# A deeper tile pipeline, shared tiles behind the experts, and a reordered start

**Trace summary.** One profiled execution on the slowest core, in us unless ns is written; L12 is line 12 of the kernel. 1 busy time (PEld: TensorE's weight loads), 2 busy tenths in 40 slices (PEclk: granted clock), 3 DMA queues, 4 the chain that ended last, 5 costly groups with the idle time before them and its releaser, 6 DMA issues.

```text
span 648.3 us, 9894 instructions
## 1 busy us (share of the span) xinstructions
PE 554.5 (86%) x3253; PEld 464.8 (72%) x3262; DVE 387.2 (60%) x653; ACT 286.8 (44%) x588; POOL 189.1 (29%) x304
## 2 busy tenths in 40 slices
PE   0699999997847667788498999999999999999993
PEld 0598898987622444455276899878988899878982
DVE  2547979775776779788435453584347552483314
ACT  2256666565216666688134324351244322352210
POOL 3253737321416458656650014000320010000000
PEclk9799999998675789899689899899999999899996
DMA  6643454436232322111252212220242120130100
GB/s 206 208 130 104 138 146 138 113 99 196 87 129 57 83 87 69 53 50 43 65 179 99 96 66 66 99 98 33 82 104 80 59 97 0 66 131 0 34 1 32
DMA packets 31356, 58.68 MB, mean 91 GB/s; under 512 B 7890, under 2 KB 19252, under 8 KB 31188
## 3 DMA queue, kind: packets, MB, share of 16 engines
q1 hardware_dynamic: 26916, 50.50, 24.2%
q0 software_dynamic: 2176, 5.52, 3.5%
q10 hardware_dynamic: 2224, 2.16, 1.0%
HBM read 52.39 MB, written 5.78 MB: 90 GB/s over the span
## 4 chain that ended last, share of the span: by engine, by line
PE 67%; DVE 14%; issue 8%; ACT 5%; POOL 3%; SPq 1%; DMA 1%; DVEq 0%; ACTq 0%; POOLq 0%
PE bank L779 21%; PE bank L751 15%; PE bank L758 7%; PE bank L594 6%; PE bank L569 4%; PE bank L700 4%; PE bank L806 2%; PE bank L789 2%; DVE hf L1359 2%; PE bank L719 2%; DVE wq L1124 1%; ACT g_sb L992 1%; PE bank L710 1%; PE bank L506 1%; POOL gat_first L1709 1%
## 5 line engine op out<-in xcount | busy, mean ns | idle before, releaser
L1465 DVE SCALAR_TENSOR_TENSOR ring_lo<-bank,ring_hi 128x512 fp32r<-128x512 f32 x96 | 66.1, 690 | 131.1 <-ACT ring_hi L1068 130.9
L1068 ACT ACTIVATE ring_hi<-bank 128x512 fp32r<-128x512 f32 x96 | 57.2, 598 | 170.2 <-PE bank L751 103.7
L751 PE MATMUL bank<-x_hi,sw 128*128 128x512 f32 x256 | 94.1, 414 | 1.4 <-DVE x_lo L1395 1.4
L779 PE MATMUL bank<-ring_hi,sw 128*128 128x512 f32 x256 | 91.4, 398 | 2.7 <-DVE nets L1404 2.3
L779 PEld LDWEIGHTS bank<-ring_hi,sw 128*128 128x128 f32 x256 | 48.9, 191 | 16.1 <-issue 5.1
L751 PEld LDWEIGHTS bank<-x_hi,sw 128*128 128x128 f32 x256 | 50.5, 197 | 13.5 <-DVE x_lo L1395 1.8
L1714 POOL TENSOR_TENSOR xs<-gat,bias_b 128x1024 f32 (+1 forms) x3 | 7.3, 2428 | 160.4 <-DVE gat L1354 160.4
L751 PE MATMUL bank<-x_lo,sw 128*128 128x512 f32 x128 | 52.6, 411 | 0.0
L779 PE MATMUL bank<-ring_lo,sw 128*128 128x512 f32 x128 | 50.8, 397 | 0.0
L1459 DVE TENSOR_TENSOR tw_lo<-raw,tw_hi 128x1024 fp32r<-128x1024 f32 x32 | 39.2, 1224 | 7.4 <-ACT tw_hi L1062 7.1
L594 PE MATMUL bank<-w_hi,h_hi 128*128 128x288 f32 x128 | 38.5, 301 | 0.0
(11 more groups left out here) (263 smaller groups left out, 1449.6 us busy)
## 6 DMA issues: line engine op xcount, KB each, us to landing
raw<-in_wi SPq DMA_DIRECT2D x16, 512.0 KB, 3.3
raw<-in_wo SPq DMA_DIRECT2D x16, 512.0 KB, 3.5
w_raw<-in_gT SPq DMA_DIRECT2D x10, 512.0 KB, 4.1
w_odd<-in_gT SPq DMA_DIRECT2D x8, 512.0 KB, 4.5
raw<-in_sw SPq DMA_DIRECT2D x8, 512.0 KB, 3.5
w_raw<-in_dT SPq DMA_DIRECT2D x5, 512.0 KB, 3.3
y_d<-ys SPq DMA_DIRECT2D x20, 128.0 KB, 1.7
x_raw<-in_xT SPq DMA_DIRECT2D x4, 512.0 KB, 6.5
```

The lines of the kernel that those rows point to most:

```text
L751: last = mm(out[:, :], w[:, k, fs], x[:, k, :], start=m == 0, stop=m == len(seq) - 1)
L779: last = mm(bank[AC[m]][:, cs], w[:, f, ms], x[:, cs], start=f == 0 and t == 0 and b != 1, stop=f == KF - 1 and t == 2, skip_group_check=True)
L1068: fn(ring[st % 3][0][:, :], bank[HB[st % 3]][:, :], ACT.Relu).then_inc(q.h4h, 1)
L1465: stt(lo[:, :], bank[HB[st % 3]][:, :], 0.0, hi[:, :].bitcast(F32), ALU.max, ALU.subtract).then_inc(q.h4l, 1)
```

**Timings so far.**

| what | value |
|---|---|
| time, median of 3 runs | 648.79 us (647.71 to 651.04) |
| profiled execution: its own time, its span | 650.01 us, 648.3 us |
| mean granted TensorE clock | 0.92 of full speed |
| busy share TensorE matmul, VectorE, ScalarE, GpSimd | 86%, 60%, 44%, 29% |
| chain that ended last, TensorE's share | 67% |

**Reference program.**

```python
x = x + attn_ref(cond_ref(x, ids, ...))     # LoRA block, then a quantised mixture of experts
x = x + ffn_ref(cond2_ref(x, types, ...))   # three dense nets mixed by a gate, then a Fourier filter
...
def bit_mlp(x, gate_proj_w, down_proj_w):
    gy = bitlinear(x, gate_proj_w)          # x is normed and rounded to 8 bits, w to -1, 0, 1
    gate, y = jnp.split(gy, 2, axis=-1)
    return bitlinear(jax.nn.silu(gate) * y, down_proj_w)
...
shared_out = bit_mlp(x_flat, shared_gate_w, shared_down_w)
for e in range(E):                          # top 2 of 8 experts, 320 rows each at most
    ...
    expert_out = bit_mlp(x_flat, expert_gate_w[e], expert_down_w[e])
    routed = routed + w_keep[:, None] * expert_out
return (routed + shared_out).reshape(B, S, H)
```

**Patch.** The pipeline's lags grow by one to three steps; the shared tiles are split 4 and 12 instead of 8 and 8; GpSimd's chain takes four tiles at a time; half of the first eight row gathers stand before the last chain; four of eight weight splits of the dense nets now stand inside the pipeline instead of six. At the start the ids are read first, the loads stand on the queues of SyncE, ScalarE and GpSimd, the first weight is split in halves, and the main products of the first two column blocks stand ahead of the low-rank product.

```diff
-NF = NT // 2
+NF = TP
-HS = 6
+HS = 8
+GROUP = 4
+QS = 3
...
-    FLIP, CUT, TURN, DOWN, OUT = 1, 5, 6, 7, 8
+    FLIP, CUT, TURN, DOWN, OUT = 2, 8, 9, 10, 11
...
-    SPLIT_AT = (3, 5, 7, 9, 11, 13)
-    CLIP_AT = (15, 17, 19)
+    SPLIT_AT = (1, 3, 5, 7)
+    CLIP_AT = (2, 4, 6)
...
-    LAST_AT = (2, 3)
-    COMBINE_AT = 40
+    LAST_AT = (0, 1, 3, 4)
+    COMBINE_AT = (39, 40, 43, 44)
...
-        x_load(0)
-        for b in range(2):
-            sp.dma_start(a_raw[:, b, :, R:R2], a["ca1"]).then_inc(q.ca_in, 16)
         first = experts_of(0)
         a_load(first)
-        for b_raw in b_raws:
-            for k in range(3):
-                sp.dma_start(b_raw[k * R2 + R:(k + 1) * R2, :], a["cb1"]).then_inc(q.c_in, 16)
         for half in range(2):
             b_load(first, half)
+        sp.dma_start(w2_raw[:, :, 0:R], a["ca2"]).then_inc(q.w2_in, 16)
+        sp.dma_start(w2_raw[:, :, R:], a["w2T"]).then_inc(q.w2_in, 16)
...
+        def up_main(f):
+            fs = slice(f * P, (f + 1) * P)
+            seq = [(w, x, k) for k in range(KD) for w, x in hlh((w1_hi, w1_lo), (x_hi, x_lo))]
+            for n, (w, x, k) in enumerate(seq):
+                mm(bank[UB[f]][:, :], w[:, k, fs], x[:, k, :], start=n == 0, stop=False, skip_group_check=True)
+
         def feed(p, prev, pre):
...
+                if first and f == KF // 2:
+                    pe.wait_ge(q.w1l, 2)
+                if f == 0 and first:
+                    pe.wait_ge(q.xl, 1)
+                    pe.wait_ge(q.w1l, 1)
+                    up_main(0)
+                    up_main(1)
+                    low_rank(0)
+                if f == 0:
+                    pe.wait_ge(q.lowl, p + 1)
+                    pe.wait_ge(q.b0_sp, 2 * p + 2)
+                    pe.wait_ge(q.b1_sp, 2 * p + 2)
+                if not first or f > 1:
+                    up_main(f)
...
-        act.dma_start(w1_raw[:, :, :], a["w1T"]).then_inc(q.w1_in, 16)
-        act.dma_start(w2_raw[:, :, 0:R], a["ca2"]).then_inc(q.w2_in, 16)
-        act.dma_start(w2_raw[:, :, R:], a["w2T"]).then_inc(q.w2_in, 16)
+        act.dma_start(x_raw[:, :, :], a["xT"][:, :, 0:PR]).then_inc(q.x_in, 16)
+        for h in range(2):
+            act.dma_start(w1_raw[:, :, half_of(F, h)], a["w1T"][:, :, half_of(F, h)]).then_inc((q.w1_in, q.w1b_in)[h], 16)
+        for b in range(2):
+            act.dma_start(a_raw[:, b, :, R:R2], a["ca1"]).then_inc(q.ca_in, 16)
...
-        low_low(0)
         v.wait_ge(q.c_in, 16 * 6)
         b_split(0)
-        v.wait_ge(q.w2h, 1)
-        tt(w2_lo[:, :, R:R2 + D], w2_raw[:, :, :], w2_hi[:, :, R:R2 + D].bitcast(F32), ALU.subtract).then_inc(q.w2l, 1)
+        low_low(0)
...
+                if isinstance(p, int) and p == 0 and f in (3, 4):
+                    w2_low(f - 3)
...
-            v.wait_ge(q.mch, 7 * (g // 2) + 6)
+            v.wait_ge(q.mch, 7 * (g // GROUP) + 6)
...
+        for b_raw in b_raws:
+            for k in range(3):
+                g.dma_start(b_raw[k * R2 + R:(k + 1) * R2, :], a["cb1"]).then_inc(q.c_in, 16)
         hold(q.ca_in, 16 * 2)
         a_split(0)
...
-        GATHERS = (1, 1, 1, 1, 2, 1, 2, 2, 1, 2)
-        EARLY = ST - sum(GATHERS)
-        SCALES_AT = (3, 5, 8, 10)
+        GATHERS = (11, 4, 5)
...
-        gather(0, EARLY)
-        for k in range(MT // 2):
-            if k in SCALES_AT:
-                expert_scales(SCALES_AT.index(k))
+        gather(0, GATHERS[0])
+        for k in range(MT // GROUP):
+            if k < E // 2:
+                expert_scales(k)
+            if GROUP * k + GROUP == MT:
+                hold(q.y_ok, NE)
+                for j in range(TE):
+                    hold(y_out[j], 16 * (E // 2))
+                gather_rows(0, 0)
             chain(k)
-            if k < len(GATHERS):
-                gather(EARLY + sum(GATHERS[:k]), GATHERS[k])
+            if k + 1 < len(GATHERS):
+                gather(sum(GATHERS[:k + 1]), GATHERS[k + 1])
+        gather_rows(0, 1)
...
-        hold(q.y_ok, NE)
-        for k in range(TE):
-            hold(y_out[k], 16 * (E // 2))
-        gather_rows(0)
```

More of the change, by code:

```diff
@@ L208, in _program @@
     r3 = Area(r3_at)
-    q_t = r3.put("q_t", [P, 2, KD, P], BF16)
+    q_t = r3.put("q_t", [P, QS, KD, P], BF16)
     q_ta = r3.put("q_ta", [P, KD, P], BF16)
@@ L213, in _program @@
     hf = r3.put("hf", [P, HS, I], F32)
-    h_t = r3.put("h_t", [P, 2, KI, P], BF16)
-    h_ta = r3.put("h_ta", [P, KI, P], BF16)
-    h_tb = r3.put("h_tb", [P, KI, P], BF16)
+    gap = Area(r1b.at)
+    h_t = gap.put("h_t", [P, 2, KI, P], BF16)
+    h_ta = gap.put("h_ta", [P, KI, P], BF16)
+    h_tb = gap.put("h_tb", [P, KI, P], BF16)
+    assert gap.at <= r2_at
     mst = r3.put("mst", [P, 9, MT], F32)
@@ L255, in sem @@
         return ctx.enter_context(nc.semaphore(name))
-    names = """x_in a_in b_in e2_in c_in ca_in cb_in m_in w1_in w2_in gw_in xs_in b1_in q_out zrow built id0 gwok xh xl w1h
+    names = """x_in a_in b_in e2_in c_in ca_in cb_in m_in w1_in w1b_in w2_in gw_in xs_in b1_in q_out zrow built id0 gwok xh xl w1h
         w1l w2h w2l m1 m1e m2 mh ml a_sp b0_sp b1_sp w2_sp b2_sp w_abs w_mm w_rd w_thr w_cmp w_out low_ps lowh lowl
@@ L282, in _program, with half_of @@
     block = ctx.enter_context(nc.Block())
+    def half_of(n, h):
+        return slice(h * n // 2, (h + 1) * n // 2)
     def hlh(w, x):
@@ L338, in _program @@
     CHUNKS = ((0, 0), (0, 1), (1, 0), (1, 1), (0, 2), (1, 2), (0, 3), (1, 3))
-    LAST_AT = (2, 3)
-    COMBINE_AT = 40
+    LAST_AT = (0, 1, 3, 4)
+    COMBINE_AT = (39, 40, 43, 44)
     def chunk_at(p):
-        return (5, 6, 8, 9, 11, 12, 14, 15) if isinstance(p, int) and p == 0 else (1, 2, 4, 5, 7, 8, 10, 11)
+        return (6, 7, 9, 10, 12, 13, 15, 16) if isinstance(p, int) and p == 0 else (1, 2, 4, 5, 7, 8, 10, 11)
     @block.sync
@@ L453, in _ @@
         sp.wait_ge(q.lg_sb, NT)
-        for m in range(4):
+        for m in range(3):
             s_load(m, 0)
@@ L458, in _ @@
             y_store(g)
+        s_load(3, 0)
+        s_load(3, 1)
         sp.wait_ge(q.xt_ps, KD)
@@ L552, in w_sum @@
             mm(bank[LG][:, WS], wmean[:, :], sums[:, 1:3], start=False, stop=True).then_inc(q.w_mm, 1)
+        def up_main(f):
[3 more added lines that the diff above has]
+                mm(bank[UB[f]][:, :], w[:, k, fs], x[:, k, :], start=n == 0, stop=False, skip_group_check=True)
         def feed(p, prev, pre):
+            first = isinstance(p, int) and p == 0
             for f in range(KF):
[L556 to L559, removed]
                 if f in (2, 3):
@@ L565, in feed @@
                     pe.wait_ge(q.c_done, TP * p)
+                if first and f == KF // 2:
[12 more added lines that the diff above has]
+                    up_main(f)
                 fs = slice(f * P, (f + 1) * P)
-                seq = [(w, x, k) for k in range(KD) for w, x in hlh((w1_hi, w1_lo), (x_hi, x_lo))]
-                for n, (w, x, k) in enumerate(seq):
-                    mm(bank[UB[f]][:, :], w[:, k, fs], x[:, k, :], start=n == 0, stop=False, skip_group_check=True)
                 for b in range(2):
@@ L601, in feed @@
             pe.wait_ge(q.b2_sp, 2 * p + 2)
-            if isinstance(p, int) and p == 0:
-                pe.wait_ge(q.w2l, 1)
+            if first:
+                pe.wait_ge(q.w2l, 2)
             down(0)
@@ L615, in feed @@
             turn_low(p, 2)
-        low_rank(0)
-        pe.wait_ge(q.w1l, 1)
         pe.wait_ge(q.id0, 4)
@@ L698, in gate_up @@
                 for n, (m, w, k) in enumerate(seq):
-                    lhs = q_t[:, g % 2, k, :] if m is None else (q_ta, q_tb)[m][:, k, :]
+                    lhs = q_t[:, g % QS, k, :] if m is None else (q_ta, q_tb)[m][:, k, :]
                     last = mm(bank[out_bank][:, :], lhs, w[:, k * 2 * I + c0:k * 2 * I + c0 + I],
@@ L859, in w_abs, with w2_high @@
             fn(w_dst(n)[:, c * F:(c + 1) * F], w_raws[odd][:, c * F:(c + 1) * F], ACT.Abs, accum_out=wsum[:, odd, c:c + 1]).then_inc(q.w_abs, 1)
-        act.dma_start(w1_raw[:, :, :], a["w1T"]).then_inc(q.w1_in, 16)
-        act.dma_start(w2_raw[:, :, 0:R], a["ca2"]).then_inc(q.w2_in, 16)
-        act.dma_start(w2_raw[:, :, R:], a["w2T"]).then_inc(q.w2_in, 16)
+        act.dma_start(x_raw[:, :, :], a["xT"][:, :, 0:PR]).then_inc(q.x_in, 16)
[3 more added lines that the diff above has]
+            act.dma_start(a_raw[:, b, :, R:R2], a["ca1"]).then_inc(q.ca_in, 16)
         act.wait_ge(q.built, 8)
+        cp(c_junk[:, 0:1], MHALF)
         x_high(0)
-        act.wait_ge(q.w1_in, 16)
-        cp(w1_hi[:, :, :], w1_raw[:, :, :]).then_inc(q.w1h, 1)
+        for h in range(2):
+            act.wait_ge((q.w1_in, q.w1b_in)[h], 16)
+            cp(w1_hi[:, :, half_of(F, h)], w1_raw[:, :, half_of(F, h)]).then_inc(q.w1h, 1)
         low_high(0)
-        act.wait_ge(q.w2_in, 32)
-        cp(w2_hi[:, :, R:R2 + D], w2_raw[:, :, :]).then_inc(q.w2h, 1)
+        def w2_high(h):
+            if h == 0:
```

(75 more changed lines are left out.)

**After the run.** The edit saved 3.3% of the run time.

The changed kernel takes 628.19 us (median; single times 624.12 to 629.31 us) beside 648.79 us before: a ratio of 0.9668 with a 95% interval of 0.9642 to 0.9693. The profiled execution spans 625.6 us, 22.7 us less than the 648.3 us of before.

The account below looks back on a forecast made before the run. It took the end to hang on a chain of waits through start, tile pipeline (second half bound by VectorE and ScalarE) and passage: 648.8 - 6 - 13 - 4 = 626 us, rounded up to 627 us, with 617 to 641 us 8 times in 10.

Parts of the forecast that it names:

- the start: Before the tile pipeline: two column blocks ahead of the low-rank product, ids and loads sooner, about 6 us less.
- the tile pipeline: From 191.77 us to the last tile's maxima at about 304 us: 112 us for 36 tiles falls to 99 us, 13 less.
- the passage to the nets: Last tile's maxima to first net matmul, 20 us: four of eight row gathers move ahead of the last chain, about 4 us less.
- the nets: The dense stage behind the start, pipeline and passage: claimed to keep its length.
- The pace: Tile pipeline: about 28 tiles at 2.5 us and eight at 3.6 us, 99 us in all.
- the longer lag: Tile pipeline, first half: takes the copy out of the ring of steps that wait on each other; no size of its own.
- the moved splits: Tile pipeline: splits move to steps in which no tile is rounded or stored; no size of its own.
- half the chains on GpSimd: Tile pipeline: GpSimd has half the chains; no size of its own.
- The low clock: Pipeline's first half: clock 0.57, VectorE busy 13.32 of 20 us, as steps wait on each other.
- a ring between steps: Pipeline's first half: steps wait on each other, and the longer lag takes the copy out of that ring; no size of its own.
- The way to a slower end: First half keeps low clock and pace, three added steps cost 3 times 2.44 us, late gathers still close the passage: 656 us.

**Why the prediction was right in size and wrong in part of its reasons.**

The forecast of 627 us stood against 628.19 us measured. Its sum was 6 us at the start, 13 us in the tile pipeline and 4 us in the passage to the nets; the traces show 2.1, 14.2 and 3.6 us, and 2.8 us in the nets, for which the forecast had nothing. That the total comes within 1.2 us is luck in part: the start fell short by 3.9 us, and the nets, which were to keep their length, gave 2.8 us of it back.

**The main cause.** Most of the gain in the tile pipeline comes from moving the weight splits (a cast on ScalarE, a subtraction on VectorE) and the clips of one expert's weight (two operations on VectorE) out of the steps in which each tile is also rounded and stored. Tiles 8 to 20 took 45.5 us before and take 30.0 us after. With only the splits and clips put back into the changed kernel they take 43.3 us, and the whole takes 635.72 us instead of 628.19 us; with only these moved in the kernel before they take 32.1 us, and the whole falls from 649.13 to 640.47 us. A split in such a step costs VectorE a wait of 1.00 us for ScalarE's cast and 1.23 us of subtraction; a clip costs it 1.95 us. In the kernel before, the three steps with a split take 4.40 us each from maximum to maximum and the three with a clip 4.19 us, 11.1 us more than six tiles at 2.45 us, of the 15.4 us between 45.5 and 30.0 us; the rest lies in the steps between them and wasn't separated, nor were splits and clips put back one without the other.

Of the whole gain this is the largest share, and not most of it. Taken in this order, the medians go from 649.13 to 640.47 us with the splits and clips alone, to 634.19 us with the new start, the 4 and 12 shared tiles and the new order of the gathers as well, and to 628.19 us with the longer lags and the chain for four tiles: 8.7, 6.3 and 6.0 us.

In steps 1 to 7 the moved work is cheaper, one split and three clips more than before. In the kernel before with only this moved, it cost 2.5 us to the maximum of tile 8 (33.3 us from the first transpose, 30.8 us without), though tiles are rounded from step 5 on there; the granted clock between 200 and 220 us was 0.61 and 0.57. In the changed kernel, which rounds no tile before step 8, it is 2.7 us (32.6 and 29.9 us), but there the clock differs too, 0.54 and 0.83. The two splits that moved on into the nets cost nothing that shows: 320.8 us from the first net matmul to the end with and without them.

**The pace.** The forecast took 2.44 us a tile from the second half of the kernel before and set 28 tiles at 2.5 us and eight at 3.6 us, 99 us together. Measured were 2.45 us for 27 tiles and 3.40 us for the first eight, 98.7 us with the lead-in. That step held.

**The reasons for it.** The forecast named three: the longer lag, the moved splits, and half the chains on GpSimd. Only the second sets the pace. The low clock, which the forecast took for that of the whole first half, holds only for the first eight tiles, 0.57 before and 0.54 after (between 200 and 220 us), and they gained nothing; between 220 and 280 us, where the gain lies, the clock before was 0.91 to 1.00. With the old lags and a chain for two tiles in an otherwise changed kernel, tiles 8 to 35 take 67.4 us against 66.1 us. That kernel takes 634.19 us, 6.0 us more than the changed one. In the profiled executions 2.9 us of that lie before the maximum of tile 8, where the first rounding comes due while GpSimd still works off eleven gathers and VectorE waits 1.49 us; 1.3 us lie behind it in the pipeline, and 1.8 us in the nets, where TensorE's clock is lower for reasons that stay open. So the lag pays as room for those gathers and not as the cure of a ring between steps, and only 1.5 us of it are traced to them.

**The start: the step that failed.** The forecast put the reordered start at 6 us, taking for granted that two column blocks ahead of the low-rank product and earlier loads would carry through to the tile pipeline. Between these two executions it is 2.1 us. TensorE did begin earlier, at 10.4 instead of 16.1 us, and the first pair's last column block ended 4.9 us sooner (33.50 instead of 38.44 us, by the chains of waits). Then it was given back. Two pieces of the chain of waits of after, then the same two of before, and the timeline of after around the second: start, length, what.

```profile
8.50 5.67 DMA a_raw<-in_ea
...
37.14 8.12 PE bank L613 x48
```

```profile
10.38 1.95 DMA a_raw<-in_ea
...
40.76 6.45 PE bank L594 x48
```

```profile
32.24 1.36 POOL L1615 TENSOR_TENSOR gw<-gw,gnorm 128x8 f32<-128x8 f32 x2 [11.43 <-DMA gnorm<-in_gnorm]
...
35.77 1.27 POOL L1592 TENSOR_TENSOR b_st<-b_raw,b_st 32x512 fp32r<-32x512 f32 x1
...
37.14 0.37 PE L613 MATMUL bank<-w_hi,h_hi 128*128 128x288 f32 x1 [1.33 <-issue]
```

The small load of the expert's first weights took 5.67 us from issue to landing, where before it took 1.95 us, so that it landed 1.8 us later although it was issued 1.9 us sooner. On its way the DMA engines had a busy share of 0.79, where before it was 0.41: ScalarE waits until 10.63 us for the second half of the first weight, and the loads that GpSimd now issues, from 3.25 us on, take over 6 us to land. Which of them slows it wasn't separated. The Trainium skill, "DMA: Bandwidth & Descriptors", section "Issuing engines are not separate DMA queues", says that DMAs started by different engines interleave on the same 16 DMA engines and that using several only saves the time to initiate them; the trace agrees, with 5.67 us beside 1.95 us.

Further on, GpSimd's list stands 11.43 us for the norm weights, its split for the down product ends at 37.04 us, and TensorE waits 1.33 us until 37.14 us; that it waits for this split is read from the times. The granted clock, 1.00 before, is 0.76 between 35 and 40 us and 0.90 between 40 and 45 us, and the first 48 down matmuls take 8.12 us instead of 6.45 us. The wait and the slower matmuls eat 3.0 of the 4.9 us. With the splits and clips put back alone, the same start kept a clock of 1.00 there, its 48 matmuls took 6.59 us, and its tile pipeline began at 187.8 us; with the lags and the chain for two tiles put back, the clock was 0.78 and 0.88, the matmuls took 8.15 us, and it began at 189.5 us. So over 1 us of what the start brings goes with the clock, and why that differs with the same start stays open. Single executions with the old start differ as well: the kernel before with only the splits and clips moved began its pipeline at 190.2 us, 1.5 us sooner than the kernel before. Every pair of old and new start gives between 0.6 and 4.0 us, and none 6 us.

**The passage.** The forecast's 4 us for four row gathers moved ahead of the last chain came as 3.6 us. All three kernels that have the halved gather and the 12 shared tiles at the end take 16.5 to 16.7 us from the last maximum to the first net matmul, both that lack them 20.0 and 20.1 us. Which of the two parts does it wasn't separated.

**The nets: the term that was missing.** The dense stage was forecast to keep its length and came out 2.8 us shorter. The chains of waits of before and of after, at the first net matmuls:

```profile
324.73 6.83 PE bank L751 x18
```

```profile
304.83 4.47 PE bank L768 x18
```

The same 18 matmuls took 2.36 us more before. The granted clock was 0.50 from 315 to 330 us before, after a stretch of 5 us in which TensorE worked for 0.73 us (one wait there was 4.27 us long); now its longest wait in the passage is 1.85 us, and the clock is 1.00 from 300 to 330 us. In the kernel before with only the splits and clips moved, whose passage is the old one, the 18 matmuls took 6.59 us again; in both other kernels with the new passage they took 4.46 us. So about 2.4 of the 2.8 us are the clock that the new passage keeps up. The Trainium skill, "TensorE: Matmul & The Clock Gate", section "What's actually happening", says that a monitor sets the share of clock pulses by how busy the array has been recently; the trace agrees, with 0.50 after the stretch that is nearly idle and 1.00 without one.

**The way to a slower end**, 656 us, assumed that the first half keeps its pace and the three added steps cost 2.44 us each. The first eight tiles did keep their pace, but the added steps fall into the lead-in and the drain: the first maximum comes 5.4 instead of 4.3 us after the first transpose, and the drain overlaps the gathers.

**What to carry to other kernels.**

In a software pipeline with lists in order, work that belongs to a later stage cost VectorE its full length, and the wait for its producer, in every steady step here; in the steps that fill the pipeline one split and three clips cost 2.5 to 2.7 us, a third of the 8.1 us that they take of VectorE. So read the pace tile by tile before changing lags: here the steady pace was the same 2.45 us before and after, and 11.1 of the 15.4 us lost lay in six steps that carried something else. A longer lag can pay where a slow producer starts late; here, with a queue of eleven gathers, it saved VectorE a wait of 1.5 us.

**What the runs showed that was not expected.**

- VectorE's cast of the same 96x1024 block takes 2.44 us before (20.33 us in, while a GpSimd subtraction runs until 22.2 us) and 0.69 us after (14.89 us in). GpSimd's subtraction of the 128x384 block, in turn, takes 2.91 us before, while VectorE subtracts a large weight, and 1.54 us after. The Trainium skill, "SBUF — State Buffer", section "Who interferes with whom", says that the two engines share a port pair and that one blocks while the other holds it; both pairs of durations agree.
- The granted clock also falls in stretches that TensorE fills: between 404.7 and 424.7 us of the kernel before it was 0.91 with TensorE busy for 20.00 of 20 us. With the same passage, the nets of single executions differ by 1.8 us (320.8 us, and 322.6 us with the lags put back) and 2.4 us (323.6 us before, and 326.0 us with the splits and clips moved alone), and their clocks differ in this way; whether that is all of it wasn't tested.
